# Local attention without its fully masked quarter: two heads share the partitions of the scores

## The diff under test

Of each head the quarter with queries 0 to 63 and keys 64 to 127 is no longer computed. The late queries (64 to 127) of a head have 128 columns of keys and the early ones 64; two heads share the 128 partitions, one on the lower and one on the upper half. A bank thus holds 2 x 128 columns of late and 2 x 64 columns of early scores, 384 instead of 512. Mask, maxima, subtraction, exponentials, transposes and weighing follow this layout: the maxima and the subtraction take two instructions instead of one, the scores of a head two matmuls instead of one, the early half of a head is weighed over 64 rows and the late half over 128. A transpose into an otherwise unused part of a bank is added once in the setup.

```diff
--- before.py
+++ after.py
@@ -66,6 +66,8 @@
     FB_SHIFT, FB_T, FB_DOWN = 4, 5, 3
     FB_UP = (0, 1, 6, 7)
     NP = NS // 2
+    W = 64
+    BANKW = CH // 2 * 3 * W
 
 
 
@@ -94,7 +96,7 @@
         ident = sb("ident", [128, 128])
         identb = sb("identb", [128, 128], bf16)
         shiftm = sb("shiftm", [128, 128])
-        bandm = sb("bandm", [128, 2, CH * 128], bf16)
+        bandm = sb("bandm", [128, BANKW], bf16)
         ropel = sb("ropel", [128, 4, DL])
         scales = sb("scales", [128, 4, DL])
         tab = sb("tab", [128, 4, DL])
@@ -148,7 +150,7 @@
         rot = sb("rot", [128, 2, 2 * INNER])
         qT = sb("qT", [128, QKB, 128])
         kT = sb("kT", [128, QKB, SLABS, 128])
-        prob = sb("prob", [128, 2, HL, 128])
+        prob = sb("prob", [128, 2, 2, BANKW])
         qkT = kT[:, :, :, :].rearrange("p (b q) n t -> p b (q n t)", b=2)
         kraw = sb("kraw", [128, 2, 2, 128])
         krot = sb("krot", [128, 128])
@@ -213,7 +215,8 @@
         l_add = signal("l_add")
         l_qkt, l_qktc = signal("l_qkt"), signal("l_qktc")
         l_s, l_pt, l_ptc, l_pv = (signal(n, HL // CH) for n in ("l_s", "l_pt", "l_ptc", "l_pv"))
-        l_max, l_sub, l_rsum, l_o, l_exp0 = (signal(n) for n in ("l_max", "l_sub", "l_rsum", "l_o", "l_exp0"))
+        l_max, l_sub = signal("l_max", 2), signal("l_sub", 2)
+        l_rsum, l_o, l_exp0 = (signal(n) for n in ("l_rsum", "l_o", "l_exp0"))
         l_exp1 = signal("l_exp1", CH)
         l_ot, l_otc, l_wo = signal("l_ot"), signal("l_otc"), signal("l_wo")
         y_attn, x_plus = signal("y_attn"), signal("x_plus")
@@ -238,6 +241,12 @@
         def ht_bank(g):
             return BIN if g < 3 else LB_HT
 
+        def late_cols(p):
+            return slice(p * 2 * W, (p + 1) * 2 * W)
+
+        def early_cols(p):
+            return slice((CH + p) * W, (CH + p + 1) * W)
+
         def down_bank(p):
             return FB_UP[3] if p == NP - 1 else FB_DOWN
 
@@ -247,7 +256,7 @@
         block = ctx.enter_context(nc.Block())
 
 
-        late = [(shiftm[:, :], ins["c_shift"]), (sq[:, 0:256], ins["c_band"]), (ropel[:, :, :], ins["c_ropel"])]
+        late = [(shiftm[:, :], ins["c_shift"]), (sq[:, 0:3 * W], ins["c_band"]), (ropel[:, :, :], ins["c_ropel"])]
         N_CONST, N_MID, N_LATE = 3, 2, len(late)
         N_SC, N_WF_IN = 6, 4 + 2 * NJ + 2
         OUT_CHUNKS = 8
@@ -349,6 +358,7 @@
             for i in range(4):
                 mm = eng.transpose(ps[:, 0, i * 128:(i + 1) * 128], wx_in[:, i, :], ident[:, :])
             mm.then_inc(setup_t, 1)
+            eng.transpose(ps[:, BO, 384:512], ident[:, :], ident[:, :])
             eng.wait_ge(setup_e, 1)
             eng.wait_ge(const_in, 16 * N_CONST)
             eng.matmul(ps[:, 1, 0:128], bc(bvcol[:, :], [128, 128]), wx[:, 3, :], start=True, stop=True).then_inc(setup_t, 1)
@@ -569,14 +579,17 @@
                     eng.wait_ge(l_qktc.sem, after(l_qktc, g))
                     for c in range(2):
                         r = slice(DL * c, DL * (c + 1))
-                        for half in range(2):
-                            eng.matmul(ps[64 * half:64 * (half + 1), LB_S + c, :], identb[r, r], bandm[r, half, :],
+                        for a in range(2):
+                            eng.matmul(ps[W * a:W * (a + 1), LB_S + c, 0:BANKW], identb[r, r], bandm[r, :],
                                        start=True, stop=True)
                     for h in range(HL):
                         r, c, i = DL * (h % 2), h % 2, h // 2
+                        p, a = i // 2, i % 2
                         q = qkT[r:r + DL, b, i * 128:(i + 1) * 128]
                         k = qkT[r:r + DL, b, INNER + i * 128:INNER + (i + 1) * 128]
-                        mm = eng.matmul(ps[:, LB_S + c, i * 128:(i + 1) * 128], q, k,
+                        eng.matmul(ps[W * a:W * (a + 1), LB_S + c, late_cols(p)], q[:, W:2 * W], k,
+                                   start=False, stop=True, skip_group_check=True)
+                        mm = eng.matmul(ps[W * a:W * (a + 1), LB_S + c, early_cols(p)], q[:, 0:W], k[:, 0:W],
                                         start=False, stop=True, skip_group_check=True)
                         if i == CH - 1:
                             mm.then_inc(l_s.sem, 1)
@@ -594,9 +607,10 @@
                         eng.wait_ge(x_v.sem, after(x_v, NS - 1))
                     if layer > 0 and s == 0:
                         eng.wait_ge(y_in.sem, after(y_in, layer * NS + NS - 1))
-                    for h in range(c * CH, (c + 1) * CH):
-                        mm = eng.transpose(ps[:, LB_P[c], (h % CH) * 128:(h % CH + 1) * 128],
-                                           prob[:, s % 2, h, :], ident[:, :])
+                    for p in range(CH // 2):
+                        eng.transpose(ps[:, LB_P[c], p * 128:(p + 1) * 128], prob[:, s % 2, c, late_cols(p)], ident[:, :])
+                        mm = eng.transpose(ps[0:W, LB_P[c], 256 + p * 128:256 + (p + 1) * 128],
+                                           prob[:, s % 2, c, early_cols(p)], ident[:, :])
                     mm.then_inc(l_pt.sem, 1)
 
                 def weigh(c):
@@ -606,9 +620,12 @@
                     if c == 1:
                         eng.wait_ge(l_v.sem, after(l_v, g))
                     for i in range(CH):
-                        for w in (slice(0, 64), slice(64, 128)):
-                            mm = eng.matmul(ps[w, LB_P[c], i * (DL + 1):(i + 1) * (DL + 1)],
-                                            probT[:, c * CH + i, w], vl[:, s % VB, 2 * i + c, :], start=True, stop=True)
+                        w = slice(W * (i % 2), W * (i % 2 + 1))
+                        cols = slice(i * (DL + 1), (i + 1) * (DL + 1))
+                        eng.matmul(ps[0:W, LB_P[c], cols], probT[0:W, c * CH + 2 + i // 2, w],
+                                   vl[0:W, s % VB, 2 * i + c, :], start=True, stop=True)
+                        mm = eng.matmul(ps[W:2 * W, LB_P[c], cols], probT[:, c * CH + i // 2, w],
+                                        vl[:, s % VB, 2 * i + c, :], start=True, stop=True)
                     mm.then_inc(l_pv.sem, 1)
 
                 def o_T():
@@ -813,9 +830,9 @@
             def prepare(layer):
                 if layer == 0:
                     eng.wait_ge(late_in, 16 * N_LATE)
-                    for half in range(2):
-                        eng.activation(bandm[:, half, :].rearrange("p (a b) -> p a b", a=CH),
-                                       bc(sq[:, 128 * half:128 * (half + 1)].unsqueeze(1), [128, CH, 128]), ACT.Copy).then_inc(setup_b, 1)
+                    for cols, of, n in ((slice(0, CH * W), slice(W, 3 * W), 2 * W), (slice(CH * W, BANKW), slice(0, W), W)):
+                        eng.activation(bandm[:, cols].rearrange("p (a b) -> p a b", b=n),
+                                       bc(sq[:, of].unsqueeze(1), [128, CH // 2, n]), ACT.Copy).then_inc(setup_b, 1)
                 eng.wait_ge(w_high, layer + 1)
                 eng.activation(wr[:, 0, :], whi[:, :].bitcast(fp32), ACT.Copy).then_inc(w_split, 1)
 
@@ -888,16 +905,16 @@
                     g, b = layer * NS + s, s % 2
                     eng.wait_ge(l_max.sem, after(l_max, g))
                     eng.wait_ge(l_pt.sem, after(l_pt, g - 2))
-                    for i in range(CH):
-                        h = CH + i
-                        eng.activation(prob[:, b, h, :], ps[:, LB_S + 1, i * 128:(i + 1) * 128], ACT.Exp,
-                                       bias=top[:, b, h:h + 1]).then_inc(l_exp1.sem, 1)
+                    for p in range(CH // 2):
+                        for cols, at in ((late_cols(p), 2 + p), (early_cols(p), 6 + p)):
+                            eng.activation(prob[:, b, 1, cols], ps[:, LB_S + 1, cols], ACT.Exp,
+                                           bias=top[:, b, at:at + 1]).then_inc(l_exp1.sem, 1)
 
                 def exps():
                     s = t - L_SCORE
                     g, b = layer * NS + s, s % 2
                     eng.wait_ge(l_sub.sem, after(l_sub, g))
-                    p = prob[:, b, 0:CH, :].rearrange("p a b -> p (a b)")
+                    p = prob[:, b, 0, :]
                     eng.activation(p, p, ACT.Exp).then_inc(l_exp0.sem, 1)
 
                 def o_T():
@@ -1224,16 +1241,20 @@
                     g, b = layer * NS + s, s % 2
                     eng.wait_ge(l_s.sem, after(l_s, g))
                     eng.wait_ge(l_exp1.sem, after(l_exp1, g - 2))
-                    eng.tensor_reduce(top[:, b, 0:HL], ps[:, LB_S:LB_S + 2, :].rearrange("p c (h k) -> p (c h) k", k=128),
-                                      AX.X, ALU.max, negate=True).then_inc(l_max.sem, 1)
+                    for at, cols, n in ((0, slice(0, CH * W), 2 * W), (4, slice(CH * W, BANKW), W)):
+                        eng.tensor_reduce(top[:, b, at:at + 4].rearrange("p (c h) -> p c h", c=2),
```

(10 more changed lines are left out.)

## The program it belongs to

```python
T, HEADS, DIM_HEAD, WINDOW, QK_SCALE = 128, 8, 64, 64, 8.0     # 32 sequences, 2 layers
...
q, k = rotary_xpos(l2norm(q) * qs, l2norm(k) * ksc)
...
bk, bv = (look_around(bk), look_around(bv))
sim = jnp.einsum('bhwid,bhwjd->bhwij', bq, bk)
mask = (i < j) | (i > j + WINDOW) | (j == -1)
sim = jnp.where(mask, -jnp.finfo(sim.dtype).max, sim)
attn = jax.nn.softmax(sim, axis=-1)
out = jnp.einsum('bhwij,bhwjd->bhwid', attn, bv)
```

## Baseline

| | |
|---|---|
| median of 3 runs | 931.32 us (930.53 to 931.69) |
| the profiled execution | 931.19 us, span 929.3 us |
| TensorE matmul, busy | 880.3 us, 95% of the span, 10794 instructions |
| VectorE, busy | 825.9 us, 89%, 1699 instructions |
| ScalarE, busy | 688.0 us, 74%, 1521 instructions |
| GpSimd, busy | 625.8 us, 67%, 632 instructions |
| 240 to 500 us (the first local layer): TensorE, VectorE, ScalarE, GpSimd busy | 251.5, 253.5, 218.6, 199.7 of 260 us |
| granted TensorE clock, 240 to 500 us | 0.99 |

### Its profile

How to read it: one execution, slowest core, us unless ns; L and a number is a source line. 1 busy time by engine, 2 the same in 40 slices (tenths; PEclk the granted TensorE clock), 3 DMA queues, 4 the chain that set the end, 5 groups by cost and what they waited for, 6 DMA issues and landing times.

```text
span 929.3 us, 29421 instructions
## 1 busy us (share of the span) xinstructions
PE 880.3 (95%) x10794; PEld 757.8 (82%) x10794; DVE 825.9 (89%) x1699; ACT 688.0 (74%) x1521; POOL 625.8 (67%) x632
## 2 busy tenths in 40 slices
PE   5999999999789999999998999798999999998998
PEld 3688788888678888888887999587888888887998
DVE  4699999996899999999997787799999999997785
ACT  2567666766578888888886666597888888887564
POOL 3576777663678777778774444776877777774563
PEclk9999999999899999999999999899999999999999
DMA  6300100000000000000000000100000000000011
GB/s 197 96 3 4 40 4 4 4 2 4 1 2 2 2 2 2 2 2 2 2 2 2 12 2 1 24 2 2 2 2 2 2 2 2 1 2 1 18 32 46
DMA packets 17869, 12.45 MB, mean 13 GB/s; under 512 B 5012, under 2 KB 16192, under 8 KB 17728
## 3 DMA queue, kind: packets, MB, share of 16 engines
q1 hardware_dynamic: 17728, 10.57, 4.0%
HBM read 8.47 MB, written 2.10 MB: 11 GB/s over the span
## 4 chain that ended last, share of the span: by engine, by line
PE 37%; POOL 25%; DVE 20%; issue 13%; ACT 2%; DVEq 1%; SPq 0%; DMA 0%; POOLq 0%; ACTq 0%
POOL rn L1495 24%; DVE ss L1193 7%; PE ps L474 6%; PE ps L718 4%; PE ps L375 4%; DVE prob L1235 4%; PE ps L419 4%; PE ps L702 2%; PE ps L704 2%; PE ps L703 2%; PE ps L365 2%; PE ps L370 2%; DVE y_all L1262 2%; DVE ssc L1201 1%; DVE rot L1217 1%
## 5 line engine op out<-in xcount | busy, mean ns | idle before, releaser
L1495 POOL TENSOR_TENSOR rn<-ssc,nhalf 128x16 f32<-128x16 f32 x64 | 241.9, 3780 | 29.1 <-DVE ssc L1201 28.8
L1486 POOL TENSOR_TENSOR t<-raw,tab 128x512 f32<-128x512 f32 x128 | 163.1, 1297 | 94.4 <-DVE rot L1217 88.9
L860 ACT ACTIVATE raw<-ps 128x1024 f32<-128x1024 f32 x64 | 65.5, 1023 | 35.5 <-PE ps L519 35.4
L1053 DVE TENSOR_REDUCE top<-ps 128x8 f32<-128x1024 f32 x64 | 78.0, 1220 | 14.3 <-PE ps L365 10.5
L517 PE MATMUL ps<-wr,hr 128*128 128x512 f32 x192 | 88.3, 460 | 0.0
L610 PEld LDWEIGHTS ps<-vl,probX 128*64 128x64 f32 x2048 | 64.9, 137 | 24.8 <-issue 20.9
L560 PE MATMUL ps<-ident,rot 128*128 128x128 f32 x512 | 68.1, 277 | 17.0 <-DVE prob L1235 7.6
L761 ACT ACTIVATE probX<-ps 128x1024 f32<-128x1024 f32 x64 | 65.9, 1029 | 24.6 <-PE ps L375 24.3
L560 PEld LDWEIGHTS ps<-ident,rot 128*128 128x128 f32 x512 | 59.4, 142 | 28.3 <-DVE rot L1217 16.9
L1217 DVE TENSOR_TENSOR rot<-t,rn 128x1024 f32<-128x1024 f32 x64 | 78.9, 1232 | 2.9 <-issue 2.9
L1209 DVE TENSOR_TENSOR t<-t 128x1024 f32<-128x1024 f32 x64 | 78.4, 1225 | 3.4 <-POOL t L1486 1.2
(11 more groups left out here) (153 smaller groups left out, 2551.2 us busy)
## 6 DMA issues: line engine op xcount, KB each, us to landing
out_dram<-x_all SPq DMA_DIRECT2D x8, 256.0 KB, 2.3
wqkv<-L_ffn_wqkv_dram SPq DMA_DIRECT2D x2, 768.0 KB, 7.1
w<-L_ffn_w_dram SPq DMA_DIRECT2D x2, 341.0 KB
x_all<-x_dram SPq DMA_DIRECT2D x1, 512.0 KB, 6.1
y_all<-ctx_dram SPq DMA_DIRECT2D x1, 512.0 KB, 7.5
wol<-L_ffn_wo_dram SPq DMA_DIRECT2D x2, 256.0 KB, 4.8
x_all<-x_dram SPq DMA_DIRECT2D x1, 256.0 KB, 3.4
y_all<-ctx_dram SPq DMA_DIRECT2D x1, 256.0 KB, 5.4
```

Of the source, the lines that this page charges most:

```text
L1053: eng.tensor_reduce(top[:, s % 2, 8 * half:8 * half + 8], ps[:, 2 * half:2 * half + 2, :].rearrange("p a (n k) -> p (a n) k", k=128), AX.X ...
L1486: eng.tensor_tensor(w[:, :, :, dst], r[:, :, :, src], bc(tab[:, 1:4:2, dst].unsqueeze(2), [128, 2, HL, H2]), ALU.mult)\
L1495: eng.tensor_tensor(rn[:, b, :], ssc[:, b, :], nhalf[:, :], ALU.pow).then_inc(l_rn.sem, 1)
```

## Expected

Three nearly equal rings bounded a local attention step, TensorE packed too. Shape changes (2.4 to 3.1 us), lost overlap (0.4) and scores (0.1), less 0.3, gave about 2.9 us, times 64: +185 us, 1115 us, range 1020 to 1160.

## Measured

Slower: a run takes 21.2% more time than it did.

The changed kernel takes 1127.59 us (median of 4 runs, 1126.44 to 1133.39) against 931.48 us: ratio 1.212, 95% interval 1.208 to 1.216, so it is 196 us slower. It lies inside the forecast range of 1020 to 1160 us, 13 us above the 1115 us that were forecast.

What follows compares the result with a forecast made beforehand.

Steps and rivals of the forecast that it cites:

- the ring of GpSimd and VectorE: In local attention, the recurring chain through the power on GpSimd, with the maxima and the rotation: 8.17 us a step.
- three rings of about 8.17 us: In a local attention step, three nearly equal recurring chains; the one shown runs through GpSimd's power, and TensorE is packed too.
- A change of shape: On TensorE, matmuls of a new shape leave the weight load unhidden: 0.10 to 0.13 us for each of about 24 changes.
- The transposes of the probabilities: On TensorE, 8 transposes alternating 128 and 64 columns were counted among about 24 shape changes, 2.4 to 3.1 us together.
- The lost overlap of the two column halves: In the weighing, records that overlapped before (30 in 1.04 us) no longer would: an estimated 16 x 0.03 = 0.4 us.
- The scores, with twice the matmuls: On TensorE, twice the score matmuls, but on four quarters of the array: only 0.1 us added.
- 0.3 us of slack and old gains: Deducted from the added TensorE time of a step: 0.3 us or so for slack and the old gains.
- The small gains on the ring: Fewer maxima columns, shorter subtraction instructions and a quarter fewer exponentials free about 0.1 us a step behind the power.
- in case that alternating small shapes cost nothing: The strongest opposing case: alternating small shapes overlap like equal ones, rings shorten 0.1 us a step, 925 us; faster 0.12.

## Review

### Why the prediction was right, and where its steps missed

**The main cause.** The weighing alternates matmuls of 64 rows by 64 columns and of 128 rows by 64 columns, and at each change the next weight load and matmul start only when the one before is nearly through (in the trace the records of one matmul last 0.33 us together, and the next load and matmul start 0.26 us behind them). The 16 matmuls of a step took 4.12 us instead of 1.08, so a step of the local attention took 10.83 us where the granted clock was full, against 8.17. The kernel before with nothing changed but 64 rows for the early halves took 1162.95 us, against 931.5. The changed kernel with one shape throughout the weighing took 923.79 us (128 rows; the upper 64 rows of the early halves then hold leftovers that don't belong in the sums) and 924.14 us (64 rows; keys 64 to 127 are then left out). The Trainium skill, TensorEngine Tiling (Array Packing), Tiling Modes, says that changing the mode, not just the tile, drains the engine; the runs agree, at 0.14 us for each change. How much of the 0.14 us is the weight load, which is no longer hidden, and how much the wait itself, no run separates.

**The 196 us in parts, from measured times.** Everything but the alternation: 923.79 - 931.5 = -7.7 us. The same matmuls grouped in fours, so with the overlap of the column halves lost and 4 changes a step: 980.60 - 923.79 = +56.8 us. This is less than 64 times the 1.35 us by which the weighing grew (2.43 against 1.08), because with one shape TensorE had about 0.3 us a step to spare, which passed in waiting for the ring of GpSimd and VectorE. The remaining 12 changes a step: 1127.59 - 980.60 = +147.0 us. Of these, 12 x 64 x 0.142 = 109 us are the changes, the price being that between 4 and 8 changes a step (980.60 and 1016.96 us, both at a granted clock of 0.992); two steps at the full clock give the same price between 8 and 16 changes (9.71 and 10.83 us). The other 38 us are put down to the clock by subtraction. An estimate from the clock itself agrees: a mean of 0.954 over 1125 us instead of 0.992 over 1016 us means some 87 us more at the lower level, and a step that had 3.4 us at the lower level (0.55 over 3.8 us) was 1.63 us longer (12.46 against 10.83), so 0.48 us is lost for each, 42 us in all.

**Step by step.**

- *The binding resource, today three rings of about 8.17 us, would become TensorE.* Right: 93% of the chain is TensorE's, and GpSimd sits idle for 196 us in all before its 64 instructions of the power, 3 us a step.
- *A change of shape costs 0.10 to 0.13 us, read from the larger distance between the last projection and the first weighing matmul.* Right in kind, a little low: 0.14 us. The 16 changes of the weighing are 2.2 us a step, where the prediction had 1.6 to 2.1. Both figures count the one change that the kernel before had there too.
- *The transposes of the probabilities, alternating 128 and 64 columns, add 8 further changes, 0.8 to 1.0 us.* This step was wrong. They start every 0.11 us, as they did when all were of 128 columns, and with the weighing mended the kernel is faster than before. The Trainium skill, TensorEngine Tiling (Array Packing), Restrictions and Gotchas, says that column tiling and the transpose mode for fp32 exclude each other on TRN2; by that rule the narrow transpose runs on whole columns and no mode changes, and the trace agrees, though no run tried another explanation.
- *The lost overlap of the two column halves: 16 x 0.03 = 0.4 us.* The product is 0.48, and it is too small: a matmul here is two records, and 32 records at 0.059 us are 1.9 us, against 1.08 us when the halves overlap: 0.8 us.
- *The scores, with twice the matmuls, add 0.1 us.* Wrong in sign: mask and scores together went from 1.43 to 1.07 us, so they give back 0.36. They now have one shape, 64 by 64, on four quarters of the array, and 384 instead of 512 columns of mask.
- *Less 0.3 us of slack and old gains.* Before the change TensorE had next to no slack: at the full clock the step grew by 2.66 us, which is the 3.04 us of the weighing less the 0.36 us of mask and scores, within 0.02. What was deducted as slack came instead from mask and scores, 0.36 us.
- *The clock.* Missing from the sum: about 38 us, 0.6 us a step.
- *The small gains on the ring, 0.1 us a step.* Right: with one shape in the weighing the ring of GpSimd and VectorE turned in 8.11 us instead of 8.17, and the kernel took 923.79 us, where the prediction had 925 us in case that alternating small shapes cost nothing.

That the total of 1115 us came so near is in part luck: the cost of the transposes, 0.8 to 1.0 us a step that was not there, stood in for the clock (0.6) and for the undersized overlap (0.4). The mechanism, a price for each change of shape in the weighing, was right. Its size was nearly right. The list of places where it is paid was not.

### What to carry to other kernels

Where TensorE is packed, price the sequence of shapes before the arithmetic: half the rows in every other matmul saved nothing and cost 3 us in a step of 8. Keep one shape through a run of small matmuls, even if part of the array multiplies zeros, and let neighbours take different column halves; where shapes must differ, group them, since each change was 0.14 us and each matmul kept from overlapping 0.05 us (0.8 us for 16). The layout itself was worth 0.8% once the shapes were equal, so a change that looks bad may be a good one with one bad instruction form in it. That gain is an upper bound here: neither kernel with one shape computes the full result, and what it costs to keep the upper rows at zero was not measured.

### What the runs showed of the hardware that I had not expected

- fp32 transposes that alternate 128 and 64 columns of weights follow each other at 0.11 us, without any cost of changing, while the matmuls that alternate 64 and 128 rows are 0.257 us apart.
- The granted clock did not fall in proportion to the changes of shape: with 4 and with 8 changes a step it stayed at 0.992, with 16 it fell to 0.954, and in the kernel before with 16 changes to 0.948. In the step shown it was at its lower level (1.2 GHz) for most of the 3.8 us right after a weighing of 4.1 us. TensorE counts as busy in all that time, so the busy row alone doesn't show it; the granted clock of the windows does. What exactly brings the clock down stays open.
- Twice as many score matmuls, on quarters of the array, were done sooner than the larger ones with 128 columns of keys for every query: 0.88 us (502.65 to 503.53) against 1.09 us (405.20 to 406.29).
